# The fourth batch's row scores spread over units (1, 1) to (2, 0), and two shifts turned later, in a decoder layer's cross attention

## The chip, the core and the metric

One NeuronCore of one Trainium2 chip runs the whole program in one launch. The metric is the device time in microseconds, the median of several runs; lower is better. TensorE has a granted clock with two levels, 1.2 and 2.4 GHz; the profile gives it as a share of 2.4 GHz.

## What is computed

A post-norm decoder layer in float32 on x of 4 batches by 256 tokens by 128 features: causal self attention with 16 heads of 64, cross attention with 16 heads of 8 against a context of 512 keys, and a mixture of 8 experts with the best 2 for each token. Cut to what matters here, the cross attention of one batch:

```
PQ, PK = rope(x1 @ Wq.T + bq), rope(ctx @ Wk.T + bk)       # 16 heads of 8
scores = where(mask, lowest, PQ . PK)                        # 256 x 512 for each head
p      = softmax(scores);  z = p . V;  x2 = layernorm(x1 + z @ Wo.T + bo)
```

The mask closes the first keys of the context, the same for every query. For the given inputs only the last 128 keys can be open, and the kernel takes the branch that works on this one tile of keys (`plan.n == 1`). Everything below speaks of that branch.

## The kernel before

**Stages.** Self attention runs over the four batches (0 to 175 us), cross attention follows (`whole_program`, 175 to 230 us), then the experts (`mixture`). Each engine has a program of its own, written in the order it executes; they meet at semaphores only.

**The softmax of a cross batch needs two passes.** First the row pass: `row_scores_unit` (L283) puts the scores of 4 heads and 128 queries, queries on the partitions, into a bank of `ps`, as 4 pairs of matmuls (L290 the mask, L291 the scores), and `row_max_unit` (L296) takes the negated maximum of each row on VectorE (L300, tile `nmaxx`). A batch has 8 such row units, `i` = 0 to 7; unit `i` uses bank `ps[i % 2]`, so it waits for the maximum of unit `i - 2`. Then the shift: `shift_parts` (L192) on GpSimd splits the maxima into three bfloat16 parts in five steps (L199 to L203), `turn_shift` (L208) transposes them on TensorE (L214), `copy_shift` (L219) copies them to `m_T` on ScalarE (L225), and `load_shift` (L229) has SyncE send them by DMA into extra rows of the operand `q_op` (L232). Shift `b` must have landed before column pass `b`, which then gives scores that are already shifted (`shift_loaded`, L1618).

**The column pass** goes by steps called units here, (b, u) with u = 0 to 3 in each batch b = 0 to 3, and a batch b = 4 that only drains. In order TensorE does in a unit (`body`, L1677): `col_unit` (L1614, column scores of 4 heads into a half of `pd`, L1622 and L1623), `pv_unit` of two units earlier (L1630, values times probabilities, L1638), the row units that `rows_at` (L1442) lists, at u = 3 of b > 0 the turning of the normalised output of batch b - 1 (L1702), then `turn_z` (L1643, L1648), at u = 3 the output projection (L1715), and at u = 3 the turning of shift b + 2 (L1728) or, for b >= 2, of the tokens for the experts (`turn_tokens`, L1611). Batches 0 and 1 are row-passed in the self attention; `rows_at` puts the row units of batch 2 into (0, 0) to (0, 2) as 3, 2, 3 and those of batch 3 into (1, 0) to (1, 2) as 3, 3, 2.

**The last queries.** Those of batch 3 come late: VectorE splits them in unit (0, 1) (L1774), SyncE stores them and loads them back in a new layout (`q_round`, L271: one store, L274, and three loads, L279). The first row unit of batch 3 waits for the three loads (`q3_loaded`) and for the copy of shift 2 (`shift_copied`), L1655 to L1658.

**The other queues.** ScalarE in a unit: exponentials (L1540), a copy of z (L1549), and `copy_shift` at u = 3. VectorE: the row maxima, at u = 2 of b >= 2 the squares of batch b - 2 (`mean_squares`, L1746, waits for `x2_done`), `norm_z` (L1791), at u = 3 the residual and its moments (L1828, L246, L247). GpSimd: the splits of shifts 1, 2, 3 in this order, and only then `layer_norm` of batches 0 to 3 (L1516 to L1519; L1496 to L1503, and L1508, L1509 for the root). SyncE (L1466): load of shift 1, round of the last queries, load of shift 2, four loads of the experts' weights (L1474, L1476), load of shift 3.

Of the kernel before, what the change touches and what calls it, by code (L numbers as in the profile page):

```python
# [32 lines left out]
B, S, D = 4, 256, 128  # L33
# [51 lines left out]
ROW_LEAD, ROWS_A_STEP, OUT_STEP = 2, 3, 3  # L85
# [133 lines left out]
def copy_shift(nc, act, g, b, bank, c0=0):  # L219

    act.wait_ge(g["shift_turned"], b + 1)
    if b:

        act.wait_ge(g["shift_loaded"], b * 16)
    nc.scalar.activation(g["m_T"][:, :], bank.ap()[0:PARTS * XH, c0:c0 + S // 2].bitcast(BF16),  # L225
                         ACT.Copy).then_inc(g["shift_copied"], 1)
# [1145 lines left out]
def whole_program(nc, g, first_part):  # L1372
# [9 lines left out]
    with ExitStack() as st:  # L1382
# [54 lines left out]
        def due(step, n, b):  # L1437

            gr = step // n - 1
            return gr if step % n == 0 and (gr >= 0 or b) and (gr < 0 or b < B) else None  # L1440

        def rows_at(plan, b, u):  # L1442

            if b >= B - ROW_LEAD:
                return []
            each = plan.rows // 8
            done = (3, 5, 8) if b == 0 else (3, 6, 8)
            if plan.n == 1:
                lo, hi = (0, *done, 8)[min(u, 3)], (*done, 8)[min(u, 3)]
            else:  # L1450
                lo, hi = min(ROWS_A_STEP * u, plan.rows), min(ROWS_A_STEP * (u + 1), plan.rows)
            return [(b + ROW_LEAD, i) for i in range(lo, hi)]

        def rows_through(plan, b, u):

            return (b + ROW_LEAD) * plan.rows + sum(len(rows_at(plan, b, v)) for v in range(u + 1))

        moe = mixture(nc, g, st, sem, locals())

# [64 lines left out]
        @block.scalar  # L1524
        def _(act):
            first_part.scalar(act)
            act.sem_inc(probs, 2)
            act.sem_inc(z_copied, 1)

            def take_w(n):  # L1530
                act.wait_ge(w_turned, n + 1)
                dst = (w1_T, w2_T)[n % 2]
                nc.scalar.activation(dst[:, 4 * (n // 2):4 * (n // 2) + 4, :], psW[n % 4].rearrange("p (a c) -> p a c", a=4),
                                     ACT.Copy).then_inc(w_copied, 1)

            def exps(plan, b, u):
                act.wait_ge(col_scores, b * plan.units + u + 1)

                act.wait_ge(pv_done, b * plan.units + u + 1)
                nc.scalar.activation(prob[:, u % 4, :], ps2[u % 2][:, :], ACT.Exp).then_inc(probs, 1)  # L1540

            def program(plan):
                n, units = plan.n, plan.units

                def copy_z(b, gr):
                    act.wait_ge(pv_done, b * units + (gr + 1) * n + 4)

                    act.wait_ge(z_turned, b * 4 + gr + 1)
                    nc.scalar.activation(z_aug[:, gr % 2, :], psx[0][:, 0:S],  # L1549
                                         ACT.Copy).then_inc(z_copied, 1)  # L1550

                def copy_v(b):

                    act.wait_ge(pv_done, b * units + 4)
                    nc.scalar.activation(v_cur[:, plan.tiles[0]:, :, :].rearrange("p t h d -> p (t h d)"),
                                         v_aug[:, b, plan.tiles[0]:, :, :].rearrange("p t h d -> p (t h d)"),
                                         ACT.Copy).then_inc(v_ready, 1)

                def copy_x1():

                    act.wait_ge(x1t_ready, 1)
                    nc.scalar.activation(x1_T[:, :], psz, ACT.Copy).then_inc(x1t_copied, 1)

                def body(b):
                    for u in range(OUT_STEP + 1 if b == B else units):
                        if b < B:
                            exps(plan, b, u)
                        gr = due(u - 1, n, b)
                        if gr is not None:
                            copy_z(b, gr)  # L1570
                        if (b, u) == (0, 1):
                            copy_x1()
                        if u == 1 and b < B:
                            copy_v(b)
                        if (b, u) == (0, 2):
                            copy_shift(nc, act, g, 1, psx[1])
                        if b == B:
                            for n_w in (2 * u, 2 * u + 1):
                                take_w(n_w)
                        if u == units - 1 and b < B - ROW_LEAD:  # L1580
                            copy_shift(nc, act, g, b + ROW_LEAD, ps[0])

                first_part.scalar_program(act)(plan)
                for b in range(B + 1):
                    body(b)
                moe.scalar(act)

            for_either(act, early_open, program)

        @block.tensor  # L1590
        def _(pe):
# [35 lines left out]
            def program(plan):  # L1627
# [21 lines left out]
                                                   ident[:, :])  # L1649
                    last.then_inc(z_turned, 1)  # L1650

                def row_unit(b, rb, i):
                    if i == 0 and rb == ROW_LEAD:
                        pe.wait_ge(ops_loaded, ALL_OPS)
                    if i == 0 and rb > ROW_LEAD:  # L1655
                        pe.wait_ge(q3_loaded, 16 * OPS_Q)

                        pe.wait_ge(shift_copied, rb)  # L1658
                    if b and i == ROWS_A_STEP * (OUT_STEP + 1):
                        pe.wait_ge(out_taken, b + 2)  # L1660
                    pe.wait_ge(row_max, rb * plan.rows + i + 1)
                    row_scores_unit(nc, pe, g, plan, rb, i, ps[i % 2])

# [13 lines left out]
                def body(b):  # L1677
                    for u in range(OUT_STEP + 1 if b == B else units):
                        if b < B:
                            col_unit(plan, b, u)  # L1680
                        if (u >= 2 or b) and (u < 2 or b < B):
                            if b == 0 and u == 2:
                                pe.wait_ge(psum_zeroed, 1)
                            pv_unit(b, u - 2)
                        if (b, u) == (0, 1):
                            last_turn()
                        if (b, u) == (0, 2):

                            pe.wait_ge(q3_out, 1)
                            turn_shift(nc, pe, g, 1, psx[1])  # L1690
                        for rb, i in rows_at(plan, b, u):
                            row_unit(b, rb, i)
                        if (b, u) == (0, 1):
                            last_queries()
                        if u == OUT_STEP and b:

                            pe.wait_ge(z_normed, b * 4 + 1)
                            pe.wait_ge(out_taken, b + 1)
                            if b < B - ROW_LEAD:
                                pe.wait_ge(row_max, rows_through(plan, b, u) + 2)  # L1700
                            for q in range(QT):
                                last = nc.tensor.transpose(psm[:, q * P:(q + 1) * P],  # L1702
                                                           z_n[:, q, :, :].rearrange("p h d -> p (h d)"), ident[:, :])
                            last.then_inc(zn_turned, 1)
                        gr = due(u - 2, n, b)
                        if gr is not None:
                            if b == 0 and gr == 0:

                                pe.wait_ge(shift_copied, 2)
                            turn_z(b, gr)  # L1710
                        if u == OUT_STEP and b:

                            pe.wait_ge(zn_copied, b)
                            for q in range(QT):
                                last = nc.tensor.matmul(psm[:, q * P:(q + 1) * P], z_T[:, q * P:(q + 1) * P],  # L1715
                                                        xw_T[:, 3, :], start=True, stop=True)
                            last.then_inc(out_ready, 1)
                        if b == B:
                            for n_w in (2 * u, 2 * u + 1):
                                turn_w(n_w, B * units + 2)  # L1720
                        if u == OUT_STEP and b >= ROW_LEAD:

                            pe.wait_ge(shift_copied, B)
                            pe.wait_ge(t_copied, b - ROW_LEAD + 1)
                            turn_tokens(b - ROW_LEAD, ps[0])
                        if u == units - 1 and b < B - ROW_LEAD:
                            turn_shift(nc, pe, g, b + ROW_LEAD, ps[0])  # L1728

                first_part.tensor_program(pe)(plan)  # L1730
                for b in range(B + 1):
# [163 lines left out]
```

## Time and profile before

| what | us |
|---|---|
| median of 3 runs (lowest, highest) | 311.83 (310.55, 312.28) |
| the profiled execution, its own time | 311.6 |
| its span, first to last instruction | 309.8 |
| TensorE busy in the span | 272.5 (88%) |
| VectorE, ScalarE, GpSimd busy | 173.5, 162.0, 89.6 |
| share of the chain that ended last: TensorE | 69% |
| share of that chain: VectorE, DMA | 13%, 4% |
| mean granted clock of TensorE | 0.979 of 2.4 GHz |

The span is what the profile's rows lie in; the run's own time is 1.8 us longer, for what lies around it. The chain is followed back from the last instruction, at each step to what released it. An idle time in brackets in a view of the timeline belongs to the instruction on whose row it stands, with the engine and line that ended it.

### The profile page before, as it was taken

The numbers are of one execution on the slowest core, as the hardware profiler recorded it, in microseconds if no ns is written. First come the engines' busy times: TensorE is split into PE (matmuls) and PEld (weight loads), VectorE is DVE, ScalarE is ACT, GpSimd is POOL, SyncE is SP. The second block draws the span as 40 slices with busy tenths as digits, with TensorE's granted clock in tenths as the row PEclk, the third lists the DMA queues.
The fourth block names the chain that finished last, engine by engine and source line by source line (L and its number), as shares of the span: only waits on it lengthen the run. The fifth ranks groups of instructions, "written<-read, shape, count | busy, mean of one in ns | idle before, by whom it ended". The sixth has DMA issues, their size and how long they took to land.

```text
span 309.8 us, 6956 instructions
## 1 busy us (share of the span) xinstructions
PE 272.5 (88%) x2200; PEld 203.2 (66%) x2200; DVE 173.5 (56%) x731; ACT 162.0 (52%) x456; POOL 89.6 (29%) x198
## 2 busy tenths in 40 slices
PE   0888899999999999999999886999995999999990
PEld 0865667687777868778677763665561486667790
DVE  0566546566684766845688682556563451332255
ACT  1336677857767776776771133255655513344410
POOL 1013444535444454434551201032344000000012
PEclk9999999999999999999999999799998897999998
DMA  7910110001003010121003106600000000000002
GB/s 221 315 25 12 31 23 0 11 15 33 8 30 85 17 34 0 55 49 39 15 1 88 21 0 180 200 5 0 3 3 0 0 0 2 1 0 0 2 4 75
DMA packets 23372, 12.42 MB, mean 40 GB/s; under 512 B 7362, under 2 KB 23077, under 8 KB 23333
## 3 DMA queue, kind: packets, MB, share of 16 engines
q1 hardware_dynamic: 22082, 11.38, 13.7%
q10 hardware_dynamic: 1254, 0.60, 0.7%
q8 instruction: 17, 0.28, 0.4%
q14 instruction: 19, 0.16, 0.2%
HBM read 10.18 MB, written 1.70 MB: 38 GB/s over the span
## 4 chain that ended last, share of the span: by engine, by line
PE 69%; DVE 13%; issue 6%; DMA 4%; POOL 2%; ACT 2%; DVEq 1%; SPq 0%; ACTq 0%; POOLq 0%
PE pd L1207 8%; PE ps L702 6%; PE px L1197 5%; PE ps L709 5%; PE ps L1197 4%; PE px L810 4%; PE ps L238 4%; PE pd L798 4%; PE pd L796 3%; PE px L829 2%; PE pd L1622 2%; PE px L1638 2%; PE pd L1623 2%; DVE nmaxx L300 2%; PE px L833 2%
## 5 line engine op out<-in xcount | busy, mean ns | idle before, releaser
L550 POOL TENSOR_TENSOR prob<-prob,rinv 128x128 f32<-128x128 f32 x64 | 25.9, 404 | 94.7 <-DVE rinv L933 94.4
L552 POOL TENSOR_TENSOR prob<-prob,rinv 128x256 f32<-128x256 f32 x64 | 39.5, 616 | 0.0
L926 DVE CUSTOM_DVE_ANT_0 prob<-pd,causal 128x128 f32<-128x128 f32 x64 | 18.3, 286 | 34.9 <-PE pd L798 16.7
L702 PE MATMUL ps<-early,big 128*128 (+1 forms) x128 | 31.3, 386 | 2.6 <-ACT ctx_T L636 1.6
L1540 ACT ACTIVATE early<-pd 128x1024 f32<-128x1024 f32 x16 | 16.4, 1024 | 30.4 <-PE pd L1623 30.4
L608 ACT ACTIVATE prob<-prob,nmax 128x256 f32<-128x256 f32 x64 | 31.9, 498 | 0.0
L1312 DVE SCALAR_TENSOR_TENSOR k_op<-pd,comb,k_op 128x128 f32<-128x128 f32 x48 | 13.5, 344 | 28.6 <-PE pd L1207 28.6
L606 ACT ACTIVATE prob<-prob,nmax 128x128 f32<-128x128 f32 x64 | 25.3, 395 | 6.8 <-DVE nmax L928 6.8
L615 ACT ACTIVATE prob_T<-px 128x384 f32<-128x384 f32 x32 | 15.7, 489 | 25.2 <-PE px L810 25.1
L1207 PEld LDWEIGHTS pd<-k_op 128*128 128x128 f32 x224 | 26.3, 192 | 3.5 <-issue 3.0
L300 DVE TENSOR_REDUCE nmaxx<-ps 128x4 f32<-128x512 f32 x32 | 20.9, 685 | 13.2 <-PE ps L291 12.4
L702 PEld LDWEIGHTS ps<-early,big 128*128 128x128 f32 x128 | 22.5, 190 | 7.1 <-ACT ctx_T L636 2.6
L928 DVE CUSTOM_DVE_ANT_0 prob<-pd,causal 128x256 f32<-128x256 f32 x64 | 26.9, 420 | 0.1
L1207 PE MATMUL pd<-k_op 128*128 (+1 forms) x224 | 26.5, 275 | 0.0
L1165 ACT ACTIVATE k_op<-ps,cols 128x512 f32<-128x512 f32 x16 | 10.9, 687 | 26.7 <-PE ps L1197 26.7
L915 DVE COPY early<-ps 128x512 f32<-128x512 f32 x32 | 21.3, 688 | 3.3 <-PE ps L702 3.3
L290 PE MATMUL ps<-maskb,identb 128*128 128x128 bf16 x128 | 17.9, 223 | 5.9 <-DVE nmaxx L300 3.4
L615 ACT ACTIVATE prob_T<-pd 128x384 f32<-128x384 f32 x32 | 15.4, 481 | 7.5 <-PE pd L810 7.4
L798 PE MATMUL pd<-early 64*128 64x256 f32 x128 | 19.3, 377 | 0.0
L290 PEld LDWEIGHTS ps<-maskb,identb 128*128 128x128 bf16 x128 | 12.2, 99 | 10.3 <-DVE nmaxx L300 4.2
L810 PEld LDWEIGHTS px<-ident,prob 128*128 128x128 f32 x96 | 10.9, 141 | 11.0 <-issue 8.9
L810 PE MATMUL px<-ident,prob 128*128 128x128 f32 x96 | 16.7, 283 | 1.5 <-POOL prob L552 1.5
(222 smaller groups left out, 604.5 us busy)
## 6 DMA issues: line engine op xcount, KB each, us to landing
q_op<-q_parts_d SPq DMA_DIRECT2D x12, 192.0 KB
big<-in_L_ffn_w SPq DMA_DIRECT2D x4, 512.0 KB, 6.5
k_op<-k_parts_d SPq DMA_DIRECT2D x36, 32.0 KB
q_parts_d<-q_parts SPq DMA_DIRECT2D x4, 192.0 KB, 2.0
z_T<-in_L_attn_K ACTq DMA_DIRECT2D x2, 256.0 KB, 4.3
early<-in_L_attn_Q SPq DMA_DIRECT2D x2, 256.0 KB, 4.2
x_n<-in_x SPq DMA_DIRECT2D x2, 256.0 KB, 6.0
big<-in_L_attn_V SPq DMA_DIRECT2D x1, 512.0 KB, 7.2
```

Source lines behind the costliest of these rows:

```text
L290: nc.tensor.matmul(dst, identb[:, :], maskb[:, q, ks], start=True, stop=False)
L300: nc.vector.tensor_reduce(g["nmax"][:, b, q, h0:h0 + plan.heads], bank[:, :].rearrange("p (h k) -> p h k", k=plan.width), AX.X, ALU.max, n ...
L550: nc.gpsimd.tensor_tensor(prob[:, s, 0:P], prob[:, s, 0:P], rinv[:, s, 0:1].broadcast_to((P, P)), ALU.mult)
L552: nc.gpsimd.tensor_tensor(prob[:, s, P:3 * P], prob[:, s, P:3 * P], rinv[:, s, 1:2].broadcast_to((P, S)), ALU.mult).then_inc(prob_ready, 1)
L608: nc.scalar.activation(prob[:, s, P:3 * P], prob[:, s, P:3 * P], ACT.Exp, scale=-1.0, bias=nmax[:, s, 1:2], accum_out=rsum[:, s, 1:2]).the ...
L615: nc.scalar.activation(prob_T[:, slot(h), :], turn_bank(h)[:, 0:3 * P], ACT.Copy).then_inc(prob_T_copied, 1)
L702: last = nc.tensor.matmul(bank[:, i * S:(i + 1) * S], qk_T[:, 8 * i + j, :], x_T[:, bass.ds(b * S, S)], start=True, stop=True)
L798: nc.tensor.matmul(bank[:, P:3 * P], y_T[r, 2 * j, P:2 * P], y_T[r, 2 * j + 1, :], start=True, stop=True).then_inc(score_ready, 1)
L810: last = nc.tensor.transpose(turn_bank(h)[:, c * P:(c + 1) * P], prob[:, h % 4, c * P:(c + 1) * P], ident[:, :])
L928: nc.vector.tensor_tensor_reduce(prob[:, s, P:3 * P], psS[h % 4][:, P:3 * P], causal[:, :], -1.0, 3.0e38, ALU.add, ALU.min, nmax[:, s, 1:2 ...
L1197: nc.tensor.matmul(psH[u][:, :], w1_cur[:, slot, t, :], t_T[:, hf * HALF:(hf + 1) * HALF], start=True, stop=True).then_inc(hid_ready, 1)
L1207: last = nc.tensor.matmul(psO[hf][:, c * D:(c + 1) * D], hid[:, slot, t, (4 * hf + c) * P:(4 * hf + c + 1) * P], w2_T[:, bass.ds(2 * e + t ...
```

## The change

The row units of batch 3 move from (1, 0), (1, 1), (1, 2), as 3, 3, 2, to (1, 1), (1, 2), (2, 0), as 2, 3, 3. Shift 2 is turned and copied in (1, 0) in place of (0, 3), and shift 3 in (2, 2) in place of (1, 3); on TensorE each comes behind `turn_z` of its unit. The row units in (2, 0) wait for the output of batch 0 to have left `ps[1]` (`out_taken`). Neither GpSimd's nor SyncE's program is changed, and the branch for all four tiles of keys keeps its places. No instruction is added or removed but waits on semaphores.

```diff
+        ROWS_AT = {(0, 0): (2, 0, 3), (0, 1): (2, 3, 5), (0, 2): (2, 5, 8), (1, 1): (3, 0, 2), (1, 2): (3, 2, 5), (2, 0): (3, 5, 8)}
         def rows_at(plan, b, u):
-            if b >= B - ROW_LEAD:
-                return []
-            each = plan.rows // 8
-            done = (3, 5, 8) if b == 0 else (3, 6, 8)
             if plan.n == 1:
-                lo, hi = (0, *done, 8)[min(u, 3)], (*done, 8)[min(u, 3)]
+                rb, lo, hi = ROWS_AT.get((b, u), (0, 0, 0))
             else:
-                lo, hi = min(ROWS_A_STEP * u, plan.rows), min(ROWS_A_STEP * (u + 1), plan.rows)
-            return [(b + ROW_LEAD, i) for i in range(lo, hi)]
+                rb, lo, hi = b + ROW_LEAD, min(ROWS_A_STEP * u, plan.rows), min(ROWS_A_STEP * (u + 1), plan.rows)
+            return [(rb, i) for i in range(lo, hi)] if rb < B else []
+        def shift_at(plan, b, u):
+            places = {(1, 0): 2, (2, 2): 3} if plan.n == 1 else {(b, plan.units - 1): b + ROW_LEAD for b in range(B - ROW_LEAD)}
+            return places.get((b, u))
...
-                        if u == units - 1 and b < B - ROW_LEAD:
-                            copy_shift(nc, act, g, b + ROW_LEAD, ps[0])
+                        if shift_at(plan, b, u) is not None:
+                            copy_shift(nc, act, g, shift_at(plan, b, u), ps[0])
...
-                    if b and i == ROWS_A_STEP * (OUT_STEP + 1):
+                    if plan.n > 1 and b and u == OUT_STEP + 1:
                         pe.wait_ge(out_taken, b + 2)
+                    if plan.n == 1 and b == ROW_LEAD:
+                        pe.wait_ge(out_taken, b + 1)
...
-                            if b < B - ROW_LEAD:
-                                pe.wait_ge(row_max, rows_through(plan, b, u) + 2)
+                            pe.wait_ge(row_max, rows_through(plan, b, u) + 2)
...
+                        if shift_at(plan, b, u) is not None:
+                            turn_shift(nc, pe, g, shift_at(plan, b, u), ps[0])
                         if u == OUT_STEP and b >= ROW_LEAD:
...
-                        if u == units - 1 and b < B - ROW_LEAD:
-                            turn_shift(nc, pe, g, b + ROW_LEAD, ps[0])
```

## Rows read from the trace of the kernel before

**Rows 1.** The page's strip of granted clock (40 slices of 7.7 us).
```profile
PEclk9999999999999999999999999799998897999998
```

**Rows 2.** The chain that ended last, 170 to 215 us: start, length, what.
```profile
188.11 4.46 DMA q_op<-q_parts_d
```

**Rows 3.** TensorE in order of time: start us, us, line, tiles [idle <-releaser].
```profile
187.50 0.44 PE L1648 MATMUL px<-ident,z_aug 128*128 128x128 f32 x2
188.56 0.29 PE L214 MATMUL ps<-identb,m_parts 128*48 128x128 bf16 x2 [0.63 <-POOL m_parts L203]
188.79 0.28 PE L1622 MATMUL pd<-mask_T,identb 128*128 128x256 bf16 x1
...
192.62 0.23 PE L290 MATMUL ps<-maskb,identb 128*128 128x128 bf16 x1 [2.22 <-DMA q_op<-q_parts_d]
...
194.04 0.26 PE L290 MATMUL ps<-maskb,identb 128*128 128x128 bf16 x1 [0.32 <-DVE nmaxx L300]
...
199.96 0.27 PE L1622 MATMUL pd<-mask_T,identb 128*128 128x256 bf16 x1
...
202.66 0.27 PE L1622 MATMUL pd<-mask_T,identb 128*128 128x256 bf16 x1
...
204.20 0.44 PE L1702 MATMUL ps<-ident,z_n 128*128 128x128 f32 x2
```

**Rows 4.** TensorE in order of time, from the third cross batch on.
```profile
206.02 0.28 PE L1622 MATMUL pd<-mask_T,identb 128*128 128x256 bf16 x1
...
207.84 0.27 PE L1622 MATMUL pd<-mask_T,identb 128*128 128x256 bf16 x1
...
209.37 0.44 PE L1648 MATMUL px<-ident,z_aug 128*128 128x128 f32 x2
...
212.99 0.44 PE L1702 MATMUL ps<-ident,z_n 128*128 128x128 f32 x2
...
215.24 0.27 PE L1622 MATMUL pd<-mask_T,identb 128*128 128x256 bf16 x1
```

**Rows 5.** Granted clock (PEclk) and DMA share where it fell, by stretch.
```profile
194.00:196.00 2.00, 1.96 (x14) 1.72 (x15) 1.47 (x4) 0.00 (x0) 0.00 (x0) 0.53 1.10 326
```

**Rows 6.** VectorE in order of time, row maxima of batch 3.
```profile
193.29 1.29 DVE L300 TENSOR_REDUCE nmaxx<-ps 128x4 f32<-128x512 f32 x2 [4.66 <-PE ps L291]
...
198.51 2.12 DVE L300 TENSOR_REDUCE nmaxx<-ps 128x4 f32<-128x512 f32 x3 [2.17 <-PE ps L291]
...
202.17 1.29 DVE L300 TENSOR_REDUCE nmaxx<-ps 128x4 f32<-128x512 f32 x2 [0.97 <-PE ps L291]
```

**Rows 7.** GpSimd in order of time: split of the fourth batch, first layer norm.
```profile
203.62 0.28 POOL L199 TENSOR_SCALAR nrest<-nmaxx 128x32 f32<-128x32 f32 x1 [15.11 <-DVE nmaxx L300]
...
204.87 0.25 POOL L203 TENSOR_TENSOR m_parts<-nrest,m_parts 128x32 bf16<-128x32 f32 x1
207.74 0.22 POOL L1496 TENSOR_SCALAR rstd<-mv 128x2 f32<-128x2 f32 x1 [2.62 <-DVE mv L247]
...
209.55 0.61 POOL L1503 TENSOR_TENSOR x2c<-mid,rstd 128x256 f32<-128x256 f32 x1
```

**Rows 8.** The chain that ended last, 228 to 262 us, same steps later.
```profile
227.54 0.62 POOL x2c L1503
...
229.54 0.45 PE ps L1702 x2
```

**Rows 9.** SyncE's queue in order of time (x counts DMAs issued).
```profile
187.28 1.27 SPq L279 DMA_DIRECT2D q_op<-q_parts_d  x3
...
206.53 0.78 SPq L232 DMA_DIRECT2D q_op<-m_T  x1
```

**Rows 10.** SyncE's queue earlier: the same three loads for the first batch.
```profile
93.55 1.39 SPq L279 DMA_DIRECT2D q_op<-q_parts_d  x3
```

**Rows 11.** One line of SyncE: durations, first and last start.
```profile
L510 SPq FUSED_REGOPS  x2: 48/48/48, 42.8 to 98.7; - x2
```

**Rows 12.** ScalarE in order of time, exponentials of unit (2, 0).
```profile
207.12 1.02 ACT L1540 ACTIVATE early<-pd 128x1024 f32<-128x1024 f32 x1 [0.62 <-PE pd L1623]
```

More of the change, by code:

```diff
@@ L1440, in due @@
             return gr if step % n == 0 and (gr >= 0 or b) and (gr < 0 or b < B) else None
+        ROWS_AT = {(0, 0): (2, 0, 3), (0, 1): (2, 3, 5), (0, 2): (2, 5, 8), (1, 1): (3, 0, 2), (1, 2): (3, 2, 5), (2, 0): (3, 5, 8)}
         def rows_at(plan, b, u):
-            if b >= B - ROW_LEAD:
-                return []
-            each = plan.rows // 8
-            done = (3, 5, 8) if b == 0 else (3, 6, 8)
             if plan.n == 1:
-                lo, hi = (0, *done, 8)[min(u, 3)], (*done, 8)[min(u, 3)]
+                rb, lo, hi = ROWS_AT.get((b, u), (0, 0, 0))
             else:
-                lo, hi = min(ROWS_A_STEP * u, plan.rows), min(ROWS_A_STEP * (u + 1), plan.rows)
-            return [(b + ROW_LEAD, i) for i in range(lo, hi)]
+                rb, lo, hi = b + ROW_LEAD, min(ROWS_A_STEP * u, plan.rows), min(ROWS_A_STEP * (u + 1), plan.rows)
[3 more added lines that the diff above has]
+            return places.get((b, u))
         def rows_through(plan, b, u):
-            return (b + ROW_LEAD) * plan.rows + sum(len(rows_at(plan, b, v)) for v in range(u + 1))
+            done = [rb * plan.rows + i + 1 for c in range(b + 1) for v in range(plan.units if c < b else u + 1)
+                    for rb, i in rows_at(plan, c, v)]
+            return max(done)
         moe = mixture(nc, g, st, sem, locals())
@@ L1650, in turn_z, with row_unit @@
                     last.then_inc(z_turned, 1)
-                def row_unit(b, rb, i):
+                def row_unit(b, u, rb, i):
                     if i == 0 and rb == ROW_LEAD:
@@ L1691, in body @@
                         for rb, i in rows_at(plan, b, u):
-                            row_unit(b, rb, i)
+                            row_unit(b, u, rb, i)
                         if (b, u) == (0, 1):
```

## Prediction

> **What bounds the kernel now.** Read the page first: TensorE is busy 88% of the 309.8 us span, and the strip of its granted clock shows 9 nearly everywhere, with a 7 in the slice from 193.6 to 201.4 us, inside the cross batches that the change touches [rows 1]. Then the chain of waits that ended last, over these batches: it is TensorE work except for one piece, a landing of 4.46 us from 188.11, the last of the three loads of batch 3's queries [rows 2]. Then TensorE in order of time [rows 3]. Unit (1, 0) starts at 188.79, after a wait of 0.63 us for GpSimd's split of shift 2. When its values matmuls are done nothing runs for 2.22 us, until the row unit at 192.62, when the loads are in. From about 194 the granted clock is 0.53 of full over 2 us, so at the lower level of 1.2 GHz [rows 5]. So this stretch loses time three ways: to the split, to the loads, and to a slow clock after an idle time of 2.2 us. Behind it units run back to back on TensorE: (2, 0) takes 207.84 - 206.02 = 1.82 us [rows 4].
>
> **The lengths that I use, at full clock.** A plain unit is 1.82 us, 1.53 of it before `turn_z` (209.37 - 207.84) [rows 4]. A unit with two row units is 202.66 - 199.96 = 2.70, so the rows and `turn_z` behind its first 1.53 are 1.17. Three row units wait for the first maximum: the third starts 194.04 - 192.62 = 1.42 after the first. Then come the third and `turn_z`: at full clock a row unit is (2.70 - 1.82) / 2 = 0.44 and `turn_z` 1.82 - 1.53 = 0.29, together 0.73. A three-row unit is then 1.53 + 1.42 + 0.73 = 3.68. At u = 3 of batch 1, turning and projecting take 206.02 - 204.20 = 1.82, of which 188.79 - 188.56 = 0.23 is `turn_shift`; without it 1.59 [rows 3, 4].
>
> **Part 1, shift 2 out of (0, 3).** (1, 0) starts where `turn_z` of (0, 3) ends, 187.50 + 0.28 = 187.78, not 188.79. It holds no row unit now: 187.78 + 1.82 + 0.23 for the turning = 189.83. The split is ready before that (TensorE left its wait for it at 188.56) [rows 3], so it costs no wait. The copy and the load now wait on ScalarE for the exponentials of (1, 0), which start 1.10 us after their unit (207.12 against 206.02) and run 1.02 [rows 12], so to 189.90, and for two copies of a quarter of that width, 0.3 to 0.5 each as an estimate: issue near 190.7. Before, a load followed the end of the turning by 206.53 - 206.02 = 0.51 [rows 4, 9], so 189.3. The load is needed at (2, 0), after 200. Queued behind it on SyncE are the experts' weights, 1.4 us later; they are first read in batch 4, after 215.24 [rows 4], 20 us and more of cover. Cost nothing.
>
> **Part 2, row units one unit later.** (1, 1) starts at 189.83 and reaches its row units at 191.36. The loads keep their issue at 187.28. If they land as before, at 192.57, TensorE waits 1.26 us to 192.62 instead of 2.22. The same loads for an earlier batch were issued from 93.55 and let SyncE go at 98.7, 5.15 us later, against 5.29 from 187.28 to 192.57 here [rows 2, 9 to 11]. Behind those no load followed at once; here four large ones do, 1.4 us later now. So the landing comes earlier by 0 to 0.3 (twice the difference of 0.14); I take 0.15. 
> With the landing at 192.57: (1, 1) ends at 192.62 + 1.17 = 193.79; (1, 2), three rows, at 197.47; (1, 3) at 197.47 + 1.53 + 1.59 = 200.59; (2, 0), three rows, at 204.27. Before, (2, 1) began at 207.84 [rows 4]: 3.6 us earlier. Two causes: 1.8 us of unit work now stands ahead of the landing, and 1.5 us of slow clock is gone. That second term in rows: from 194.04 to 199.96 the kernel took 5.92 us for 0.73 + one three-row unit of 3.68 = 4.41 [rows 3], so 1.5 too long. (0.23 of the 3.6 is only lent: shift 3 is still to be turned.) In (1, 3) L1702 needs `norm_z`, which stands behind the last maximum of (1, 2): that ends at 195.32 + 0.67 + 2.12 = 198.11 (lengths in part 3), and L1702 followed the last maximum by 204.20 - 203.46 = 0.74 before, so 198.85 against 199.00 on TensorE; a cover of 0.15, and what exceeds it is lost. The new wait for `out_taken` in (2, 0) costs nothing: the output of batch 0 is added on VectorE at once after the projection, and TensorE has 1.53 us of (2, 0) in front of the row units.
>
> **Part 3, what is late next.** GpSimd runs the split of batch 3 first and the layer norm of batch 0 behind it. The last maximum: VectorE starts 193.29 - 192.62 = 0.67 us after the first row unit [rows 3, 6] and takes 2.12 for three; the first row unit of (2, 0) starts at 200.59 + 1.53 = 202.12, so it ends at 204.91. Before, it ended at 202.17 + 1.29 = 203.46 [rows 6]. This maximum is thus 1.45 us later, although TensorE is 3.6 ahead. The split starts 0.16 later and takes 204.87 + 0.25 - 203.62 = 1.50, the layer norm a gap of 0.15 and 209.55 + 0.61 - 207.74 = 2.42 [rows 7]: `x2` at 209.14, 1.0 before the old 210.16. In (2, 2) VectorE waits for `x2`, then does the squares, and behind them in its queue stands `norm_z`, for which TensorE's L1702 of (2, 3) waits. How long that takes is in the chain two batches later, where this very path ends last: `x2` done at 228.16, L1702 at 229.54, 1.38 us [rows 8]. So L1702 starts at 209.14 + 1.38 = 210.52. TensorE is there at 204.27 + 1.82 + 1.82 + 0.23 + 1.53 = 209.67 and waits 0.85. Before, it was 212.99 [rows 4]: **2.47 us gained**. Without a hidden wait it would be 3.32. The root for the tokens' scale has 1.4 us beside this and stays covered as before.
>
> **Part 4, shift 3 in (2, 2).** That unit starts at 206.09 on TensorE; exponentials until 208.21, two copies of 0.3 to 0.5, issue near 209.0. It is needed at (3, 0), 210.52 + 2.25 = 212.77 (before 212.99 to 215.24). The trace has no landing for it alone; bounds are 5.3 (the three query loads) and, from the old issue at 206.53, which nothing waited for, 0.8. I take 2.5 and no wait; at 5.3 it would cost 1.5.
>
> **Sum.** 2.47 + 0.15 = 2.6 us off the profiled execution: 311.6 - 2.6 = 309.0, span 307.2. The median shown is 0.2 above that execution, so 309.2 as a median.
>
> **The rivals.** (a) *The clock still falls* once at the wait in (1, 1). For it: the wait is 1.26 us, twice the 0.63 of (0, 3), in a slice where the strip reads 9 [rows 1, 3], so no row shows that such a wait is harmless. Against it: half the idle time that came before the old fall. The 1.5 us come back, since they lie ahead of the maxima: gain 1.1, time 310.7. (b) *More is gained*: the layer norm is hidden, or the loads land at 192.1: gain 3.4 to 3.8, time 308.2. Against it: the sum of GpSimd's rows leaves no room. (c) *Slower*: the clock falls twice, once in (1, 1) and once behind the new wait of 0.85 us in (2, 3), each at 1.5 us: 2.6 - 1.5 - 1.5 = -0.4, time 312.2. It decides from the second fall on; against it, between the two waits TensorE has work for all but some 0.5 us in each three-row unit, over 17 us. The Trainium skill, TensorE: Matmul & The Clock Gate, The HAM clock gate, holds that the half rate is the default and recent activity lifts it, which says that both waits count with what stands around them; the row agrees only for the old fall. (d) *Shift 3 lands late*, 5.3 us after issue: gain 1.1, time 310.7. (e) *The change doesn't do what it says*: the first row unit still waits for the same landing, and the work taken ahead of it is only idle time moved, so the end stays: 311.8. Against it: unit (1, 1), 1.82 us of TensorE work, stood behind the landing and now stands ahead of it. Besides these, the strip shows the clock low in three later slices (8, 8, 7) [rows 1]; shifting the experts' stage by 2.6 us may add or remove some 1 us there.
>
> **How the numbers follow.** Forecast 0.55 at 309.2, its own range 308.2 to 310.2; (a) 0.17; (b) 0.12; (c) 0.06; (d) 0.05; (e) 0.05. The range of 8 in 10 takes in (b) and (a): 307.8 to 311.1. The measurement can tell about 0.5%, 1.56 us, so faster ends at 310.27. Faster: nearly all of the forecast (0.52), (b), and a fifth of (a) and (d): 0.68. Slower by over 1.56 us: a part of (c) with a worse later stage, 0.04. Same: the rest, 0.28.
>
> **What the changed profile would show.** The wait before the first row unit of batch 3 at 1.1 to 1.3 us, not 2.2, inside (1, 1); granted clock 1.00 from 194 to 198; the first unit of batch 2 about 5.4 us earlier, near 200.6; a new wait of VectorE's L1749 for GpSimd's L1503, and L1702 near 210.5; no wait for a DMA at (3, 0). If the clock row reads 0.5 anywhere from 190 to 215, (a) or (c) is on. The prediction is wrong if L1702 comes after 212 or before 209.8.

## The result, and the profile after

The changed kernel takes 307.56 us (median of 20 executions, 305.40 to 311.50) against 310.61 us for the kernel before on the same chips (20 executions, 307.29 to 313.55). The ratio is 0.9915, with a 95% interval from 0.9886 to 0.9944: 0.85% faster, 2.6 us of 310.6. The forecast was 311.83 to 309.2, a ratio of 0.9916; the 311.83 was the median of the kernel before's first three executions, 1.2 us above the 310.61 of its twenty. The forecast and the measurement agree as ratios; as a plain time, 307.56 lies just below the stated range of 307.8 to 311.1, since its starting point was 1.2 us too high. The ratios here and below leave out the executions with the lowest clocks and the medians keep them, so the two can differ by a few tenths of a per cent.

| profiled execution | before | after |
|---|---|---|
| its own time | 311.6 | 305.47 |
| span | 309.8 | 303.7 |
| TensorE busy | 272.5 | 267.9 |
| mean granted clock | 0.979 | 0.994 |

The two spans differ by 6.1 us, far more than the medians, which differ by 3.05. So the profiled executions must be compared by stage. First the page of after, its head and its strip of granted clock:

```profile
span 303.7 us, 6959 instructions
...
PEclk9999999999999999999999999999999999999997
```

The 7 of [rows 1] in the slice from 193.6 us is gone, and so are the 8, 8 and 7 in the experts' stage, which the change does not touch. The low last slice, at the kernel's end, is in both. Then TensorE of after in order of time, as in [rows 3] and [rows 4] (lines from L1442 on have moved by 5 or 6: L1653 is `turn_z`, L1627 the first matmul of a unit, L1643 the values, L1708 and L1721 the turning and the projection, L1616 the tokens' turning):

```profile
187.79 0.27 PE L1627 MATMUL pd<-mask_T,identb 128*128 128x256 bf16 x1
...
189.69 0.29 PE L214 MATMUL ps<-identb,m_parts 128*48 128x128 bf16 x2
189.91 0.28 PE L1627 MATMUL pd<-mask_T,identb 128*128 128x256 bf16 x1
...
190.91 0.62 PE L1643 MATMUL px<-early,v_cur 128*9 128x256 f32 x8
192.33 0.23 PE L290 MATMUL ps<-maskb,identb 128*128 128x128 bf16 x1 [0.80 <-DMA q_op<-q_parts_d]
...
193.49 0.27 PE L1627 MATMUL pd<-mask_T,identb 128*128 128x256 bf16 x1
...
196.45 0.23 PE L290 MATMUL ps<-maskb,identb 128*128 128x128 bf16 x1 [0.32 <-DVE nmaxx L300]
...
197.15 0.27 PE L1627 MATMUL pd<-mask_T,identb 128*128 128x256 bf16 x1
...
198.68 0.44 PE L1708 MATMUL ps<-ident,z_n 128*128 128x128 f32 x2
...
200.18 0.27 PE L1627 MATMUL pd<-mask_T,identb 128*128 128x256 bf16 x1
...
203.23 0.22 PE L290 MATMUL ps<-maskb,identb 128*128 128x128 bf16 x1 [0.41 <-DVE nmaxx L300]
...
203.92 0.27 PE L1627 MATMUL pd<-mask_T,identb 128*128 128x256 bf16 x1
```

```profile
205.73 0.27 PE L1627 MATMUL pd<-mask_T,identb 128*128 128x256 bf16 x1
...
207.63 0.29 PE L214 MATMUL ps<-identb,m_parts 128*48 128x128 bf16 x2
...
210.06 0.44 PE L1708 MATMUL ps<-ident,z_n 128*128 128x128 f32 x2 [0.59 <-DVE z_n L1806]
...
212.06 0.41 PE L1616 MATMUL ps<-ident,t_n 128*128 128x128 f32 x2 [0.34 <-DVE t_n L1764]
212.31 0.27 PE L1627 MATMUL pd<-mask_T,identb 128*128 128x256 bf16 x1
```

The wait for the query loads is 0.80 us in (1, 1), against 2.22 in (1, 0). The unit after it, from 193.49, has matmuls of 0.27 us; before, those of the unit behind the landing took 0.42 (L1622 at 195.69). (2, 1) starts at 203.92 against 207.84, and (3, 0) at 212.31 against 215.24: 2.93 us earlier. In front of L1708 stands the new wait, 0.59 us for VectorE's `norm_z`. What VectorE itself waited for, and GpSimd in front of it:

```profile
203.89 0.69 DVE L300 TENSOR_REDUCE nmaxx<-ps 128x4 f32<-128x512 f32 x1 [0.21 <-PE ps L291]
...
208.72 0.29 DVE L1755 COPY x_n<-x2c 128x256 f32<-128x256 f32 x1 [2.13 <-POOL x2c L1508]
```

```profile
204.75 0.28 POOL L199 TENSOR_SCALAR nrest<-nmaxx 128x32 f32<-128x32 f32 x1 [16.23 <-DVE nmaxx L300]
...
205.99 0.24 POOL L203 TENSOR_TENSOR m_parts<-nrest,m_parts 128x32 bf16<-128x32 f32 x1
206.26 0.22 POOL L1501 TENSOR_SCALAR rstd<-mv 128x2 f32<-128x2 f32 x1
...
208.07 0.61 POOL L1508 TENSOR_TENSOR x2c<-mid,rstd 128x256 f32<-128x256 f32 x1
```

The last maximum ends at 204.58, the split (L199 to L203) follows at 204.75, and the layer norm starts 0.03 us behind the split with no idle time of its own: GpSimd's queue is what was late next. VectorE waited 2.13 us for `x2`, at the head of its queue, with `norm_z` behind it.

Behind (3, 0) nothing of the two kernels differs but the clock. The granted clock of the experts' stage, before and then after, in stretches of 2 us (columns: busy time of the five engines with counts, clock, DMA share, GB/s):

```profile
238.00:240.00 2.00, 1.42 (x4) 0.27 (x4) 0.48 (x1) 0.03 (x1) 0.00 (x0) 0.62 0.00 0
240.00:242.00 2.00, 2.00 (x4) 0.70 (x3) 0.00 (x0) 0.59 (x1) 0.00 (x0) 0.53 0.00 0
254.00:256.00 2.00, 2.00 (x8) 1.00 (x7) 0.69 (x1) 0.32 (x1) 0.00 (x0) 0.89 0.00 0
256.00:258.00 2.00, 2.00 (x4) 0.88 (x3) 0.00 (x0) 1.05 (x2) 0.00 (x0) 0.50 0.00 0
```

```profile
194.00:196.00 2.00, 2.00 (x29) 1.28 (x27) 1.09 (x5) 1.30 (x2) 0.00 (x0) 1.00 1.11 352
196.00:198.00 2.00, 1.68 (x21) 1.38 (x18) 1.83 (x5) 0.00 (x0) 0.00 (x0) 1.00 1.14 303
238.00:240.00 2.00, 2.00 (x12) 1.00 (x11) 0.37 (x3) 1.37 (x2) 0.40 (x1) 1.00 0.00 0
240.00:242.00 2.00, 2.00 (x6) 0.95 (x5) 1.93 (x26) 1.10 (x2) 0.00 (x0) 1.00 0.00 0
...
256.00:258.00 2.00, 2.00 (x15) 1.52 (x14) 1.38 (x6) 0.00 (x0) 0.00 (x0) 1.00 0.00 0
```

Two falls in the stage of before are not in that of after. Each kept the clock low for 3.4 us, so it cost at most 1.7 us (an estimate from these rows), and the two account for the 6.1 - 2.9 = 3.2 us that are left. The spread of single executions, below, shows that such falls come and go in both kernels; they belong to no part of the change.

### The profile page after: what moved, and what is told of

It is laid out like the page before. It is cut to its first block, busy times and chain, and to the rows that moved or that the text cites. A ratio compares the mean times of both kernels' runs of the same rounds, so it can differ in the third digit from the quotient of the medians.

```text
span 303.7 us, 6959 instructions
## 1 busy us (share of the span) xinstructions
PE 267.9 (88%) x2200; PEld 201.6 (66%) x2200; DVE 173.3 (57%) x731; ACT 161.7 (53%) x456; POOL 89.3 (29%) x198
## 4 chain that ended last, share of the span: by engine, by line
PE 67%; DVE 14%; issue 6%; DMA 4%; POOL 4%; ACT 2%; DVEq 1%; SPq 1%; ACTq 0%; POOLq 0%
PE pd L1207 8%; PE ps L702 7%; PE ps L709 5%; PE px L1197 5%; PE ps L1197 4%; PE px L810 4%; PE ps L238 4%; PE pd L798 4%; PE pd L796 3%; PE px L829 3%; DVE nmaxx L300 2%; PE px L831 2%; PE px L833 2%; DMA ident<-const_ident 2%; PE ps L290 2%
## 5 line engine op out<-in xcount | busy, mean ns | idle before, releaser
L615 ACT ACTIVATE prob_T<-px 128x384 f32<-128x384 f32 x32 | 15.6, 489 | 25.2 <-PE px L810 25.1
L709 PE MATMUL ps<-early,xb_T 128*128 128x512 f32 x32 | 15.9, 618 | 2.3 <-DVE early L915 2.3
```

The lines of the kernel that those rows point to most:

```text
L615: nc.scalar.activation(prob_T[:, slot(h), :], turn_bank(h)[:, 0:3 * P], ACT.Copy).then_inc(prob_T_copied, 1)
L709: nc.tensor.matmul(bank[:, :], xb_T[:, (n // 2) * P:(n // 2 + 1) * P], v_T[:, (n % 2) * 512:(n % 2) * 512 + 512], start=True, stop=True).t ...
```

## The experiments

Two measures are used. One is the ratio of the timed executions, which carries the chance of the falls. The other is a landmark in each profile: the time from the issue of the three query loads (SyncE's L279; everything ahead of it is the same in all kernels) to the tokens' turning in (2, 3), which is the last step that the change can move. It was 214.99 - 187.28 = 27.71 us before and 212.06 - 187.28 = 24.78 after.

| kernel | first row unit of batch 3, us after the issue | landmark, us | median us | ratio to before (95%) | executions |
|---|---|---|---|---|---|
| before | 5.34 | 27.71 | 310.61 | 1 | 20 |
| after | 5.05 | 24.78 | 307.56 | 0.9915 (0.9886 to 0.9944) | 20 |
| e4 after, again | 5.07 | 24.83 | 307.82 | 0.9914 (0.9879 to 0.9949) | 12 |
| e1 shift 2 alone | 5.07 | 28.40 | 308.95 | 0.9963 (0.9921 to 1.0004) | 12 |
| e8 the same, again | 5.04 | 27.40 | 309.91 | 0.9955 (0.9906 to 1.0003) | 12 |
| e2 rows and shift 3 alone | 5.30 | 25.05 | 307.28 | 0.9927 (0.9886 to 0.9968) | 12 |
| e3 before, wait filled | 5.36 | 26.16 | 308.38 | 0.9931 (0.9888 to 0.9974) | 12 |
| e11 e1, wait filled | 5.31 | 26.12 | 308.45 | 0.9940 (0.9898 to 0.9983) | 11 |
| e5 after, norm first | 5.02 | 24.10 | 307.13 | 0.9896 (0.9848 to 0.9945) | 12 |
| e9 e5, wait filled | 5.48 | 24.56 | 306.76 | 0.9884 (0.9839 to 0.9929) | 6 |
| e6 after, norm later | 5.24 | 26.81 | 310.10 | 1.0001 (0.9960 to 1.0043) | 10 |
| e7 after, weights held | 5.05 | 24.80 | 306.65 | 0.9900 (0.9828 to 0.9971) | 4 |
| e10 before, weights held | 5.06 | 28.38 | 309.78 | 0.9936 (0.9894 to 0.9979) | 10 |
| e12 before, again | 5.23 | 28.53 | 312.36 | none | 1 |

e1 to e4 ran beside one set of executions of before (median 310.71), e5 to e8 beside a second (311.51), e9 to e12 beside a third (310.80). A fall of the clock behind the landmark is not in the landmark, only in the time.

**e4, the changed kernel again.**

> The changed kernel again, on the chip of the other three. All theories: 2.6 us faster than before (2 to 3.5), the first L1627 of (3, 0) at 212.3 us.

Measured: 0.9914 and a landmark of 24.83. (3, 0) comes 25.1 us after the issue, against 25.0; its start is at 211.8 and not at 212.3, because in this execution the issue itself came 0.55 us sooner. The gain repeats.

**e1, shift 2 alone.**

```diff
+                        if plan.n == 1 and (b, u) == (1, 0):
+                            turn_shift(nc, pe, g, 2, ps[0])
                         for rb, i in rows_at(plan, b, u):
                             row_unit(b, rb, i)
...
-                        if u == units - 1 and b < B - ROW_LEAD:
+                        if u == units - 1 and b < B - ROW_LEAD and not (plan.n == 1 and b == 0):
                             turn_shift(nc, pe, g, b + ROW_LEAD, ps[0])
```

`copy_shift` moves likewise on ScalarE.

> Only shift 2 is moved, from (0, 3) to (1, 0), there ahead of the row units; the row units keep their places. My theory: TensorE starts (1, 0) about 0.8 to 1.0 us earlier, but the row unit of (1, 0) still waits for the landing near 192.6, so the gained time turns into a longer wait (3.0 us in place of 2.2), the clock still falls behind it, and the time is that of before within 0.3 us, or a little worse by the clock. Rival (the split's wait was worth its 0.6 to 1.0 us by itself): 0.6 to 1.0 us faster than before.

TensorE of e1 in order of time:

```profile
190.34 0.29 PE L214 MATMUL ps<-identb,m_parts 128*48 128x128 bf16 x2
193.34 0.29 PE L290 MATMUL ps<-maskb,identb 128*128 128x128 bf16 x1 [2.70 <-DMA q_op<-q_parts_d]
```

The 0.63 us that the split had cost turned into a wait of 2.70 us for the loads in place of 2.22: nothing was won on TensorE, as expected. In this profile the clock was low from 193.1 to 199.9 us, twice as long as before, where it was low from 194.1 to 197.5 [rows 5], and it fell while TensorE was still waiting; the landmark is 28.40. Yet the timed executions came out 1.2 us below before, with an interval that reaches to 1. So it ran once more.

**e8, the same kernel again.**

> The kernel with only shift 2 moved, once more. The first time it came out 1.2 us below before, with an interval from 2.5 below to 0.1 above, where I expected nothing. My theory: the order on TensorE up to the landing gains nothing (the wait for the landing took up what the split gave back, 2.7 us in place of 2.2), but the landing comes 0.27 us earlier since shift 2 and the weights go out later: 0.3 us below before. Rival: the split's wait is worth 0.6 to 1.2 us.

Measured: the landmark is 27.40, just the 0.3 us below before that my theory named; the ratio is 0.9955, again over 1 us below, again with an interval that reaches to 1. Averaged, the two samples give 0.41% below, give or take 0.32% (worked out from the two intervals), and the 0.1% of the landmark's 0.3 us just lies in that. So the move may be worth nothing but the landing, or up to 0.7%; the two samples alone cannot tell.

**e2, the rows and shift 3 alone.**

```diff
-            places = {(1, 0): 2, (2, 2): 3} if plan.n == 1 else ...
+            places = {(0, 3): 2, (2, 2): 3} if plan.n == 1 else ...
```

> The changed kernel with shift 2 put back to (0, 3). My theory: the wait for the split is back (0.6 us) and the wait for the landing is shorter by the 0.8 to 1.0 us that (1, 0) starts later, so nothing is lost against the changed kernel except what the landing moves: with shift 2 and the experts' weights issued 1.2 us earlier again it should land at 192.57 as before if traffic behind it delays it (0.3 us lost), at 192.28 if not. Rival: shift 2's place is worth 0.6 to 1.0 us of the gain.

```profile
189.54 0.29 PE L214 MATMUL ps<-identb,m_parts 128*48 128x128 bf16 x2 [0.62 <-POOL m_parts L203]
...
193.49 0.23 PE L290 MATMUL ps<-maskb,identb 128*128 128x128 bf16 x1 [0.30 <-DMA q_op<-q_parts_d]
```

The split's wait is back with 0.62 us, and the wait for the loads has shrunk to 0.30 in place of 0.80. The landmark is 0.25 later than after's, all of it in the landing (5.30 against 5.05); the median is not above the changed kernel's. Beside the moved rows, moving shift 2 is worth no more than what the landing moves, 0.25 us in this profile, and the timing does not show even that.

**e3, the wait filled in the kernel before.** The matmuls write into a free bank and nobody reads them.

```diff
+                        if plan.n == 1 and (b, u) == (1, 0):
+                            pe.wait_ge(row_max, 3 * plan.rows + 2)
+                            for _ in range(18):
+                                nc.tensor.matmul(ps[1][:, 0:S], identb[:, :], mask_T[:, KT - 1, :], start=True, stop=True)
                         for rb, i in rows_at(plan, b, u):
```

> The kernel before with 18 matmuls without use (mask tile, 256 columns, into ps1) in (1, 0) ahead of the row units, about 2 us that fill the idle time before the landing. My theory: the granted clock stays at 1.00 from 194 to 198 and the stretch from the first row unit of (1, 0) to the start of (2, 1) takes 13.7 us in place of 15.2, so up to 1.5 us off the time of before. Rival (the fall has nothing to do with the idle time, or costs nothing that the chain feels): no change.

TensorE of e3, and its clock by stretch:

```profile
190.37 2.14 PE L1694 MATMUL ps<-mask_T,identb 128*128 128x256 bf16 x18
192.62 0.23 PE L290 MATMUL ps<-maskb,identb 128*128 128x128 bf16 x1
```

```profile
194.00:196.00 2.00, 1.96 (x26) 1.50 (x26) 1.77 (x5) 0.17 (x1) 0.00 (x0) 1.00 1.11 329
196.00:198.00 2.00, 1.68 (x30) 1.24 (x23) 1.05 (x2) 1.34 (x3) 0.00 (x0) 1.00 1.13 315
```

The row unit comes no earlier than before (5.36), all work is in its old place and 2.14 us of useless work were added, and the landmark is 27.71 - 26.16 = 1.55 us earlier, the ratio 0.9931. The stretch from the first row unit to (2, 1) took 13.65 us, as expected, and 15.22 before. This is the price of the slow clock alone, in the very size that the prediction read out of [rows 3].

**e11, shift 2 moved and the wait filled.** e1 with 24 such matmuls behind `turn_shift`.

> Only shift 2 moved, with 24 matmuls without use (2.6 us) in (1, 0) in the wait for the landing, which keep TensorE busy. Theory that shift 2's move is worth the landing's 0.3 us and the rest of its 1.1 to 1.4 us was the clock: the token turning of (2, 3) comes 25.8 to 25.9 us after the query loads' issue (27.4 without the filling, 26.16 with the filling alone), and the time is 0.3 us below the filling alone, 1.8 to 2.6 us below before. Rival (the move is worth over 1 us by itself): 3 us and more below before.

Measured: landmark 26.12 and 308.45 us, the same as the filling alone (26.16, 308.38). The landing came at 5.3, not at the 5.05 that I had counted on, which is why the landmark is not the 25.85 expected. By the landmark, over 1 us for the move by itself is ruled out once the wait is filled; the two timings agree too, but their intervals of 0.4% each way could hide a microsecond. Whatever e1 and e8 gained beyond the landing, if anything, went away when the wait was filled, so the idle wait and the clock behind it are the likely place; that is argued and not shown.

**e5, the layer norm ahead of the split.**

```diff
-                for b in range(1, B):
-                    shift_parts(nc, pool, g, plan, b)
-                with pool.Fori(0, B) as b:
+                if plan.n == 1:
+                    shift_parts(nc, pool, g, plan, 1)
+                    shift_parts(nc, pool, g, plan, 2)
+                    layer_norm(0, root=False)
+                    shift_parts(nc, pool, g, plan, 3)
+                    layer_norm(0, first=False)
...
+                with pool.Fori(1, B) as b:
                     layer_norm(b)
```

> The changed kernel with GpSimd's layer norm of batch 0 up to x2 ahead of the split of batch 3, and its root behind the split. My theory: the path last maximum, split, layer norm, squares, norm_z is what L1708 of (2, 3) waited 0.6 us for; with the norm first x2 is done near 204.5, VectorE's L1755 waits for nothing, L1708 starts 0.6 us earlier counted from the issue of the three query loads (22.2 us in place of 22.8), and the time is up to 0.6 us below the changed kernel. Rival (that wait is covered by something later): no gain against the changed kernel.

GpSimd and VectorE of e5:

```profile
203.77 0.61 POOL L1510 TENSOR_TENSOR x2c<-mid,rstd 128x256 f32<-128x256 f32 x1
204.49 0.30 POOL L199 TENSOR_SCALAR nrest<-nmaxx 128x32 f32<-128x32 f32 x1
```

```profile
206.25 0.28 DVE L1768 COPY x_n<-x2c 128x256 f32<-128x256 f32 x1
```

`x2` is done at 204.38, 0.06 us behind the end of the last maximum (203.63 + 0.69 = 204.32), and the split starts 0.17 behind that maximum, as in after; the norm lies in time in which GpSimd had waited for that maximum. VectorE waits for nothing, and the landmark is 24.10, 0.7 us ahead of after. The ratio to before is the best of the kernels without filling, 0.9896, though its interval overlaps that of after: the 0.7 us are shown by the profile, and the timing does not speak against them.

**e6, the layer norm later.**

```diff
+                for n in range(5):
+                    nc.gpsimd.tensor_scalar(mid[:, 0, 0:QT], neghalf[:, 0:QT], 1.0, None, ALU.mult).then_inc(pool_extra, 1)
+                    pool.wait_ge(pool_extra, n + 1)
                 with pool.Fori(0, B) as b:
```

> The changed kernel with five small GpSimd steps more (about 1.2 to 1.6 us) between the split of batch 3 and the layer norm of batch 0. My theory: they lie on the path to L1708 of (2, 3) in full, which starts 1.2 to 1.6 us later, and the time is as much above the changed kernel. Rival (GpSimd is off the path but for 0.6 us): 0 to 0.6 us.

TensorE of e6, and its clock around that wait:

```profile
213.56 0.44 PE L1712 MATMUL ps<-ident,z_n 128*128 128x128 f32 x2 [2.42 <-DVE z_n L1810]
```

```profile
212.00:214.00 2.00, 0.44 (x4) 0.42 (x4) 1.22 (x8) 0.00 (x0) 0.97 (x3) 1.00 0.00 0
214.00:216.00 2.00, 1.71 (x8) 1.35 (x7) 1.53 (x7) 0.00 (x0) 0.15 (x1) 0.52 0.00 0
216.00:218.00 2.00, 2.00 (x14) 1.19 (x15) 1.41 (x6) 0.03 (x1) 0.34 (x2) 0.50 0.03 8
218.00:220.00 2.00, 2.00 (x14) 0.91 (x7) 0.37 (x2) 1.36 (x2) 1.83 (x3) 0.50 0.01 4
220.00:222.00 2.00, 2.00 (x17) 1.05 (x16) 0.22 (x1) 0.83 (x1) 0.00 (x0) 0.77 0.00 0
```

The five steps put 1.8 us between split and norm, with the waits between them, and the wait of L1712 (after's L1708) rose from 0.59 to 2.42 us, by 1.83, so they lie on the path in full; the 1.2 to 1.6 us expected had sized the steps too small. The landmark rose by 26.81 - 24.78 = 2.0, 0.2 of it a later landing (5.24). And behind the wait of 2.42 us the clock fell, from 214 to past 220 us, a fall that none of the four profiles with a wait of 0.59 or 0.60 there shows. Most of this fall lies behind the landmark. The whole gain of the change is gone: the ratio is 1.0001 against 0.9915, 0.86% or 2.7 us more for 1.8 us of steps.

**e7 and e10, the experts' weights held on SyncE until the query loads have landed,** in the changed kernel and in the one before.

```diff
                 load_shift(sp, g, 2)
+                sp.wait_ge(q3_loaded, 16 * OPS_Q)
                 for n in range(2):
```

> The changed kernel with the experts' weights held on SyncE until the three query loads have landed. Theory that traffic behind them delays them: so far the first row unit of batch 3 started 5.34, 5.30 and 5.35 us after their issue where shift 2 followed 2.0 us behind them, and 5.05 to 5.07 where it followed 3.2 us behind; with no weights at all in the last microsecond it should be 4.9 to 5.05, and the time as the changed kernel within 0.2 us. Rival (only shift 2 matters, or nothing): 5.05 as before.

> The kernel before with the experts' weights held on SyncE until the three query loads have landed; shift 2 still follows them 2.0 us after their issue. If shift 2's load delays them, the first row unit of batch 3 stays at 5.3 us after their issue; if it is the weights (2.8 us behind), it moves to 5.0 to 5.1. Time as before, 0 to 0.3 us less.

The row unit came 5.05 and 5.06 us after the issue, where 4.9 to 5.05 and 5.0 to 5.1 were expected. For e7 four executions give no verdict on the time against the changed kernel. e10 took 1.0 us less than before by its median and 2.0 by its ratio, where 0 to 0.3 was expected: a miss, and its profile, with a late landmark of 28.38, does not explain it. e10 has shift 2's load at 2.08 us behind the query loads, as before, and only the weights are later, so here shift 2's load is not what costs time. With the weights 2.8 us behind, four profiles gave 5.34, 5.30, 5.36 and 5.23 (before, e2, e3, e12). With the weights 4 us behind or held, ten gave 5.02 to 5.07 seven times, but also 5.24, 5.31 and 5.48 (e6, e11, e9). The weights lean on the landing by 0.25 us as it seems, but something else does as well at times, and which is not settled.

**e9, norm first and the wait filled.** e5 with 8 such matmuls in (1, 1).

> The kernel with the layer norm ahead of the split, and 8 matmuls without use (0.9 us) in (1, 1) in the wait for the landing. The changed kernel has had no fall of the clock in this stretch in any profile, so theory one expects nothing more than the norm's 0.7 us: L1708 of (2, 3) at 22.1 us after the issue of the query loads, time as with the norm alone. Theory two, that the wait of 0.8 us still costs a fall in some executions: the same 22.1 us in a profile, but the median 0.5 to 1 us lower.

The loads landed late in this profile (5.48), and the landmark is as much later than e5's (0.46). 306.76 against 307.13 us is no difference that six executions can show. It is left open whether the short wait that remains still costs a fall now and then.

**e12, the kernel before, one more profile.**

> The kernel before once more, for a second profile of it. Theory: the clock falls behind the wait of 2.2 us again, for one or two stretches of some 3.4 us; the row unit of batch 3 comes 5.3 us after the issue of the query loads. Rival (the fall in the first profile was an accident): granted clock 1.00 up to 230 us.

Its clock by stretch:

```profile
192.00:194.00 2.00, 0.12 (x2) 0.13 (x3) 0.00 (x0) 0.60 (x2) 0.00 (x0) 0.89 0.75 174
194.00:196.00 2.00, 2.00 (x20) 1.80 (x20) 0.89 (x2) 0.00 (x0) 0.00 (x0) 0.50 1.12 339
196.00:198.00 2.00, 2.00 (x14) 1.65 (x13) 1.66 (x5) 0.00 (x0) 0.00 (x0) 0.50 1.06 303
198.00:200.00 2.00, 2.00 (x16) 0.66 (x14) 0.03 (x1) 1.10 (x2) 0.00 (x0) 0.50 0.96 291
200.00:202.00 2.00, 1.68 (x25) 1.51 (x24) 1.29 (x2) 0.50 (x2) 0.00 (x0) 0.90 0.02 6
```

The clock falls again, and this time stays low for twice as long as in [rows 5]. So this wait has two outcomes, and e1 and e10 had the long one as well: landmarks of 28.38 to 28.53, against 27.40 (e8) and 27.71 with the short one. The two differ in when the clock fell. In the three long ones it was low some 0.3 us before the wait had ended (here from about 193.56, with the row unit at 193.88) and stayed so for 6.8 us. In the two short ones it fell 1.5 and 1.8 us after the row unit had started and stayed low for 3.4 us.

**The mean clock of all executions** points the same way without profiles. The profile of after has 0.994 with no fall but the one at the kernel's end, which all fourteen profiles have. Of the kernel before, 86 executions, over all comparisons, reach at most 0.989. So do all 34 of e1, e8 and e10, which keep a wait of 1.87 us or more. Of the kernels with that wait shortened or filled, 21 of 89 reach 0.993 or 0.994: after with e4 5 of 32, e2 3, e3 4, e5 2, e9 1, e11 4, e7 2. So each of the 86 had a fall besides that at its end. The mean does not say where, but all five profiles with this wait had one there, and none of the nine with it shortened or filled.

The other falls are what spreads each kernel over 5 to 6 us, and they are not only in the experts' stage. There every profile has a wait of 1.73 us for the last tokens, and the clock fell behind it in ten of the fourteen (not in after, e5, e6, e7). In the self attention, every profile has a wait of 1.47 us that ends near 33 us, and in four of the fourteen (e1, e2, e6, e12) the clock was low for 3.4 us from about there on. In these four the query loads were issued at 188.2 to 188.8, in the other ten at 186.7 to 187.4: over a microsecond that has nothing to do with the change, and the reason for counting from the issue. By their mean clock, the executions of after took 305.40 to 305.73 at 0.994, 306.6 to 307.3 at 0.988 or 0.989, and 310.8 to 311.5 at 0.979.

## Why the prediction held, step by step

**What bounds the stretch** held: the landing of the query loads is the fixed point, and what stands ahead of it on TensorE is free.

**Part 1** held: shift 2 costs nothing at its new place and gains nothing by itself (e2, e11). Its load went out at 190.45, where 190.7 was worked out. The times of e1 and e8 may hold more than that. They lie 1.1 to 1.4 us below before by their ratios, each with an interval that reaches to 1; e11, with the wait filled, is at the level of e3; e10, which also keeps the wait, is 1.0 to 2.0 lower than before in the same way. They had fewer or shorter falls: 12 of the 24 executions of e1 and e8 have a mean clock of 0.987 or more, against 18 of 86 of before. Which falls these are, the mean does not say; why, and whether it is more than chance, stays open.

**Part 2** held, but the wait came out shorter than the sign of 1.1 to 1.3 us that the prediction named. It was forecast at 1.26 us and measured at 0.80: the landing came 0.29 us sooner, TensorE reached the row units 0.08 later, and the profile's idle time starts some 0.09 later than the 1.53 us with which the prediction counted. The starts of the units came out within 0.3: (2, 0) was due at 200.59 - 0.15 = 200.44 and came at 200.18, (2, 1) at 204.27 - 0.15 = 204.12 and came at 203.92. The term for the clock, 1.5 us, was measured at 1.55 (e3). That term was right for the profile that it was read from; e12 shows that the same wait can cost 0.8 us more in another execution, so a single profile gave the lower of two prices, by luck of the execution. The prediction had the cause right, and nothing in it said that the price has two values. The landing moved by 0.29 us, and I had taken 0.15 between 0 and 0.3. The Trainium skill (DMA: Bandwidth & Descriptors, Queues, rings and completion order) says that descriptors are consumed in ring order, and I took that to mean that later loads cannot hold up earlier ones, so that the landing would not move. The same passage also says that a later descriptor may finish its write before an earlier one, so it does not promise that. In most profiles the landing did move, as told under e7 and e10.

**Part 3** held: the step that is late next is GpSimd's split with the norm behind it. L1708 was due at 210.52 - 0.15 = 210.37 and came at 210.06; the wait was sized at 0.85 us and was 0.59. Two small terms made up the 0.3: `x2` came at 208.68, where 209.14 less 0.15 was worked out, since the last maximum ended 0.2 sooner and the norm followed the split in 0.03 us and not in 0.15. e5 and e6 moved this wait both ways and the end followed.

**Part 4** held: no wait for a load of shift 3 stands in front of (3, 0). The load went out at 208.39, and 3.9 us remained.

**The sum** was 2.6 us. The ratio gives 2.6 as well, with an interval from 1.7 to 3.5, the medians 3.05, and the profile's landmark 2.9; that the ratio meets the forecast to a tenth is luck. The landmark's extra 0.3 us are those that L1708 came sooner. In the prediction's terms: 1.55 us for the clock (e3), 1.8 for the unit moved ahead of the landing and 0.3 for the landing, less 0.6 for the wait of L1708, make 3.05 for 2.93 found.

**The rivals.** (a), that the clock still falls in (1, 1): in no profile: the six kernels with the rows moved and nothing filled waited 0.30 to 0.96 us there at a clock of 1.00. (b), that more is gained: the norm was not hidden, but e5 shows what hiding it brings. (c), the second fall behind the wait in (2, 3): not at 0.59 us, but e6 made it happen at 2.42 and lost the whole gain, so the mechanism was real; no run tried a wait between the two there. (d) and (e) did not occur. The 1 us that I allowed for the experts' stage was too little for one execution, where two falls made 3.2 us; the medians of twenty carry far less of it.

## What to carry to other kernels

Work that is independent of a late transfer and stands behind its wait is worth moving ahead of it, up to the length of the wait; and where TensorE's wait is like those here, 1.87 to 2.70 us with a fall around every one, the slow clock has to be counted as well, here 1.5 us and more for 2.2 us of idle time. After such a move look at what the moved producer feeds on an in-order queue: here the last maximum came 1.1 us later, and a layer norm that could have run at once stood behind it on GpSimd. Where falls of the clock spread single executions by more than the effect, count each profile from a common event ahead of the change to the last step that it can move, and keep the medians of many executions as the verdict.

## What the runs showed of the hardware

Useless matmuls made a kernel faster: 2.14 us of them in a wait took 1.55 us off the landmark and 0.7% off the time (e3, ratio 0.9931). In the cross batches the granted clock fell at the end of or behind each of the six long waits of TensorE in a profile (1.87 us in e10, 2.06 in e12, 2.22 before, 2.42 in e6, 2.68 in e8, 2.70 in e1), and behind none of the twelve of 0.19 to 0.96 us that stand in (1, 0), (1, 1) or (2, 3). Between these lie two waits of the other stages: the clock fell behind the one of 1.73 us in ten of fourteen profiles, and around the one of 1.47 us in four of fourteen. Before also had a fall from about 255.8 us on, where no wait of TensorE since 240 us was longer than 0.23. The clock stayed low for 3.4 us or for 6.8, in two executions of the same kernel (before and e12). Three loads that SyncE had issued 2.8 us ahead of 2 MB of weights landed about 0.25 us later than with the weights held back or 4 us behind, in most profiles and not in all.
